# Eight-layer adjacency network: column scales moved to GpSimd and a rearranged load stage

### What does this kernel compute?

```python
h = relu(layernorm(x))
z = h
for W in (W1, W2, W3, W4, W5, W6):        # 256>128, 128>128, 128>64, 64>128, 128>128, 128>256
    z = relu(adj @ (z @ W))
x = x + z
h = relu(layernorm(x))
a = adj + eye
d = a.sum(1) ** -0.5
x = x + relu((d[:, None] * a * d[None, :]) @ h @ W7)
```

### What was edited?

The scale of a column is computed on GpSimd instead of VectorE. It no longer masks the exponent bits: it multiplies by 2^23 + 1 and subtracts, which rounds the value to one bit, and the reciprocal of that power of two is an integer subtraction from a constant. The first block comes as two loads of half its columns. Five warming products (two and three) are put behind the first two transposes. The mean is subtracted rather than its negative added. ScalarE's copy of the fourth piece's transposes moves behind the sums of block 2, and the copies of the last two pieces go to VectorE. The bound of layer 1 takes W1's largest entry (times D) instead of the largest entry of the product with W1. On TensorE the fourth piece's product with W1 goes ahead of the weights' norms, and the last two blocks' row sums go behind other products.

```diff
-            load_columns(0)
+            sp.dma_start(ring[:, 0, 0:N // 2], adj_t[0:P, 0:N // 2]).then_inc(left_in, 16)
+            sp.dma_start(ring[:, 0, N // 2:N], adj_t[0:P, N // 2:N]).then_inc(row_in[0], 16)
...
+            def column_scale(c):                                    # GpSimd
+                c = slice(c, c + 1)
+                pool.wait_ge(abs_done, c.stop)
+                nc.gpsimd.tensor_scalar(colz[:, c], rowsum[:, c], TINY, TO_HALF, ALU.max, ALU.mult)
+                pool_then(nc.gpsimd.tensor_scalar(colk[:, c], rowsum[:, c], TINY, TO_HALF * ONE_BIT, ALU.max, ALU.mult))
+                pool_then(nc.gpsimd.tensor_tensor(colz[:, c], colk[:, c], colz[:, c], ALU.subtract))
+                pool_then(nc.gpsimd.tensor_tensor(ainv[:, c], colk[:, c], colz[:, c], ALU.subtract))
+                nc.gpsimd.tensor_tensor(ascale[:, c].bitcast(I32), mirror[:, :], ainv[:, c].bitcast(I32),
+                                        ALU.subtract).then_inc(a_scale, 1)
+            deviations(0)
+            deviations(1)
+            for c in range(NC):
+                column_scale(c)
+                if c in (0, 1, 5, 9):
+                    deviations({0: 2, 1: 3, 5: 4, 9: 5}[c])
...
                 column_sums(c + 1)                                  # ScalarE
                 if c == 0:
                     hT_copy(2)
+                if c == 1:
+                    hT_copy(3)
                 high_halves(c)
...
-                if c in (0, 5, 9):
-                    hT_copy({0: 3, 5: 4, 9: 5}[c])
...
-                step(nc.vector.tensor_scalar(t16[:, a:b], mv[:, a:b, 0], -1.0, None, ALU.mult))
...
-            def column_scale(c):                                    # VectorE
-                c = slice(c, c + 1)
-                dve.wait_ge(abs_done, c.stop)
-                step(nc.vector.tensor_scalar(colz[:, c], rowsum[:, c], TINY, TO_HALF, ALU.max, ALU.mult))
-                step(nc.vector.tensor_scalar(ainv[:, c].bitcast(I32), colz[:, c].bitcast(I32), EXPONENT, None,
-                                             ALU.bitwise_and))
-                nc.vector.reciprocal(ascale[:, c], ainv[:, c]).then_inc(a_scale, 1)
+            def hT_taken(p):
+                a, b = pieces[p]
+                dve.wait_ge(hT_mm, p + 1)
+                nc.vector.tensor_copy(hT[:, a:b, :], work01[:, 0:(b - a) * D].rearrange(
+                    "p (c f) -> p c f", c=b - a)).then_inc(hT_done, 1)
...
             def diagonals(g):
+                dve.wait_ge(a_scale, (g + 1) * CG)
...
-                nc.vector.tensor_reduce(bnd[:, h:h + 1], z1_h[h], AX.XY, ALU.max, apply_absolute_value=True)
+            def w1_maximum():
+                dve.wait_ge(w_first, 16)
+                nc.vector.tensor_reduce(red[:, 2:3], W1, AX.XY, ALU.max, apply_absolute_value=True)
...
             transposes(0)                                           # TensorE
+            keep_warm(2, 2)
             first_z(0)
             transposes(1)
+            keep_warm(3, 2)
             columns(0)
...
             columns(2)
+            first_z(3)
             weight_norm_products()
-            first_z(3)
             columns(3)
...
             last_columns((2,), (12, 13))
-            row_sums((14, 15))
             small_a(1, 0)
             last_columns((2,), (14, 15))
+            row_sums((14, 15))
             tab_rows(3)
```

More of the change, by code:

```diff
@@ L34 @@
 EXPONENT = 0x7F800000
+MIRROR = 0x7F000000
 TINY = 1e-30
@@ L38 @@
 EPS = 1e-5
+ONE_BIT = 2.0 ** 23 + 1.0
 def adjacency_net(nc, x, adj, adj_t, w1, w2, w3, w4, w5, w6, w7, out):
@@ L84, in adjacency_net @@
         rowsum = sb("rowsum", [P, NC], F32)
+        colk = sb("colk", [P, NC], F32)
         colz = sb("colz", [P, NC], F32)
@@ L115, in adjacency_net @@
         s6 = sb("s6", [P, 1], F32)
+        mirror = sb("mirror", [P, 1], I32)
         spare = sb("spare", [P, CG], F32)
@@ L163, in adjacency_net @@
         row_in = [sem(f"row_in{s}") for s in range(CG)]
+        left_in = sem("left_in")
         w_first = sem("w_first")
@@ L273, in _, with pool_then, deviations @@
                                     pattern=[[-1, P]], channel_multiplier=1).then_inc(consts, 1)
-            pool.wait_ge(consts, 3)
-            for p, (a, b) in enumerate(pieces):
+            nc.gpsimd.memset(mirror[:, :], MIRROR).then_inc(consts, 1)
+            pool.wait_ge(consts, 4)
+            pool_steps = [1]
+            def pool_then(ins):
+                pool_steps[0] += 1
+                ins.then_inc(pool_step, 1)
+                pool.wait_ge(pool_step, pool_steps[0])
+            def deviations(p):
+                a, b = pieces[p]
                 pool.wait_ge(ln_var, p + 1)
                 nc.gpsimd.tensor_tensor(rstd[:, a:b], var[:, a:b], half[:, a:b], ALU.pow).then_inc(ln_pow, 1)
-            nc.gpsimd.partition_all_reduce(spare[:, 0:1], half[:, 0:1], P, RMAX).then_inc(pool_step, 1)
-            pool.wait_ge(pool_step, 2)
+            def column_scale(c):
[13 more added lines that the diff above has]
+                    deviations({0: 2, 1: 3, 5: 4, 9: 5}[c])
+            pool_then(nc.gpsimd.partition_all_reduce(spare[:, 0:1], half[:, 0:1], P, RMAX))
             pool.wait_ge(red_done, 1)
@@ L293, in _ @@
             nc.gpsimd.tensor_tensor(spare[:, :], half[:, 0:CG], half[:, 0:CG], ALU.mult).then_inc(pool_step, 1)
-            pool.wait_ge(pool_step, 3)
+            pool.wait_ge(pool_step, pool_steps[0] + 1)
             nc.gpsimd.tensor_tensor(spare[:, :], spare[:, :], half[:, 0:CG], ALU.pow).then_inc(pool_step, 1)
@@ L311, in column_sums @@
             def column_sums(c):
+                if c == 0:
+                    act.wait_ge(left_in, 16)
                 act.wait_ge(row_in[c % CG], 16 * (c // CG) + 16)
@@ L512, in centred @@
                 for c in range(a, b):
-                    last = nc.vector.tensor_scalar(h_c[c // CG % 2][:, c % CG, :], xs[:, c, :], t16[:, c:c + 1], 0.0,
-                                                   ALU.add, ALU.max)
+                    last = nc.vector.tensor_scalar(h_c[c // CG % 2][:, c % CG, :], xs[:, c, :], mv[:, c, 0:1], 0.0,
+                                                   ALU.subtract, ALU.max)
                 last.then_inc(xm_done, 1)
@@ L525, in z1_scaled @@
                 last.then_inc(z1_ready, 1)
-            def column_scale(c):
-                c = slice(c, c + 1)
-                dve.wait_ge(abs_done, c.stop)
-                step(nc.vector.tensor_scalar(colz[:, c], rowsum[:, c], TINY, TO_HALF, ALU.max, ALU.mult))
-                step(nc.vector.tensor_scalar(ainv[:, c].bitcast(I32), colz[:, c].bitcast(I32), EXPONENT, None,
-                                             ALU.bitwise_and))
-                nc.vector.reciprocal(ascale[:, c], ainv[:, c]).then_inc(a_scale, 1)
+            def hT_taken(p):
+                a, b = pieces[p]
+                dve.wait_ge(hT_mm, p + 1)
+                nc.vector.tensor_copy(hT[:, a:b, :], work01[:, 0:(b - a) * D].rearrange(
+                    "p (c f) -> p c f", c=b - a)).then_inc(hT_done, 1)
             def low_halves(c):
@@ L551, in diagonals @@
                                         ALU.mult).then_inc(diag_ready, 1)
-            def z1_maximum(h):
-                nc.vector.tensor_reduce(bnd[:, h:h + 1], z1_h[h], AX.XY, ALU.max, apply_absolute_value=True)
+            def w1_maximum():
+                dve.wait_ge(w_first, 16)
+                nc.vector.tensor_reduce(red[:, 2:3], W1, AX.XY, ALU.max, apply_absolute_value=True)
             def z_maximum(l, width):
@@ L612, in own_maxima @@
                 nc.vector.tensor_reduce(red[:, 1:2], ainv[:, :], AX.X, ALU.max)
-                nc.vector.tensor_tensor(red[:, 2:3], bnd[:, 0:1], bnd[:, 1:2], ALU.max)
                 dve.wait_ge(r_mm, 5)
@@ L622, in bounds @@
                 step(nc.vector.tensor_scalar(K[:, 2:3], K[:, 7:8], cnorm[:, 2:3], redm[:, 2:3], ALU.mult, ALU.mult))
-                step(nc.vector.tensor_scalar(bnd[:, 2:3], K[:, 2:3], TINY * TO_HALF, None, ALU.max))
+                step(nc.vector.tensor_scalar(bnd[:, 2:3], K[:, 2:3], float(D), TINY * TO_HALF, ALU.mult, ALU.max))
                 take_scale(2)
@@ L645, in _ @@
             centred(2)
-            column_scale(0)
             z1_scaled(1)
-            column_scale(1)
             ln_stats(3)
             centred(3)
+            w1_maximum()
             z1_scaled(2)
             for c in range(NC - 2):
-                if c == 4:
+                if c == 5:
                     diagonals(0)
-                if c == 6:
+                    hT_taken(4)
+                if c == 7:
                     diagonals(1)
-                if c == 10:
+                if c == 9:
+                    hT_taken(5)
+                if c == 11:
                     diagonals(2)
@@ L662, in _ @@
                     z1_scaled(c // 4 + 3)
-                    if c == 6:
-                        z1_maximum(0)
                 low_halves(c)
@@ L668, in _ @@
```

(10 more changed lines are left out.)

### What does the profiler show before the change?

One profiled execution on the slowest core, in us unless ns is written; L12 is line 12 of the kernel. 1 busy time (PEld: TensorE's weight loads), 2 busy tenths in 40 slices (PEclk: granted clock), 3 DMA queues, 4 the chain that ended last, 5 costly groups with the idle time before them and its releaser, 6 DMA issues.

```text
span 382.5 us, 4959 instructions
## 1 busy us (share of the span) xinstructions
PE 370.5 (97%) x1848; PEld 187.4 (49%) x1850; DVE 158.2 (41%) x383; ACT 152.1 (40%) x187; POOL 17.7 (5%) x29
## 2 busy tenths in 40 slices
PE   6989999899999999999999999999999999999995
PEld 5544545355455454544454444445554555555552
DVE  3579998788310041241232532036644311310212
ACT  3599899962322453343330000031334420410401
POOL 2101010000000000000003001011001000000000
PEclk9899999999999999999999999999999999999999
DMA  7957675602355546423200000000000010010101
GB/s 256 381 187 272 234 259 222 219 27 68 154 219 219 219 141 215 195 110 118 103 0 2 0 0 1 2 0 0 2 0 0 3 55 2 0 55 2 55 2 55
DMA packets 10178, 38.76 MB, mean 101 GB/s; under 512 B 944, under 2 KB 6064, under 8 KB 6064
## 3 DMA queue, kind: packets, MB, share of 16 engines
q1 hardware_dynamic: 10160, 38.51, 28.0%
HBM read 36.41 MB, written 2.10 MB: 101 GB/s over the span
## 4 chain that ended last, share of the span: by engine, by line
PE 89%; DVE 4%; DMA 3%; ACT 2%; issue 1%; SPq 0%; DVEq 0%; POOL 0%; ACTq 0%
PE acc L937 18%; PE acc L938 18%; PE acc L939 18%; PE acc L890 11%; PE acc L963 6%; PE acc L966 3%; PE acc L977 3%; DMA ring<-in_adj_t 3%; PE work L884 2%; DVE at_lo L541 1%; PE acc L1014 1%; PE work L997 1%; ACT at_hi L323 1%; PE work L1108 1%; PE work L986 1%
## 5 line engine op out<-in xcount | busy, mean ns | idle before, releaser
L937 PE MATMUL acc<-at_lo,z_hi 128*128 128x512 f16 (+1 forms) x256 | 97.0, 379 | 0.0
L938 PE MATMUL acc<-at_hi,z_lo 128*128 128x512 f16 (+1 forms) x256 | 97.0, 379 | 0.0
L939 PE MATMUL acc<-at_hi,z_hi 128*128 128x512 f16 (+1 forms) x256 | 97.0, 379 | 0.0
L939 PEld LDWEIGHTS acc<-at_hi,z_hi 128*128 128x128 f16 x256 | 25.1, 98 | 30.2
L541 DVE SCALAR_TENSOR_TENSOR at_lo<-ring,ascale,at_hi 128x2048 f16<-128x2048 f32 x16 | 37.6, 2348 | 3.7 <-ACT at_hi L323 3.7
L937 PEld LDWEIGHTS acc<-at_lo,z_hi 128*128 128x128 f16 x256 | 25.2, 99 | 28.1 <-issue 0.7
L938 PEld LDWEIGHTS acc<-at_hi,z_lo 128*128 128x128 f16 x256 | 25.1, 98 | 27.9 <-issue 0.3
L890 PE MATMUL acc<-ring,z_hi 128*128 128x512 f32 x64 | 30.7, 627 | 1.3 <-DMA ring<-in_adj_t 1.1
L323 ACT ACTIVATE at_hi<-ring,ascale 128x2048 f16<-128x2048 f32 x16 | 31.8, 1990 | 0.1
L890 PE MATMUL acc<-ring,z_lo 128*128 128x512 f32 x64 | 29.4, 597 | 1.7 <-DMA ring<-in_adj_t 1.6
L963 PE MATMUL acc<-at_hi,z_hi 128*128 128x512 f16 x128 | 30.8, 380 | 0.0
(11 more groups left out here) (188 smaller groups left out, 382.3 us busy)
## 6 DMA issues: line engine op xcount, KB each, us to landing
ring<-in_adj_t SPq DMA_DIRECT2D x16, 1024.0 KB, 4.9
ring<-in_adj SPq DMA_DIRECT2D x16, 1024.0 KB, 4.8
xs<-in_x SPq DMA_DIRECT2D x3, 512.0 KB, 10.6
out<-xs SPq DMA_DIRECT2D x3, 512.0 KB, 2.9
xs<-in_x SPq DMA_DIRECT2D x2, 256.0 KB, 4.7
w7s<-in_L_gnn_W SPq DMA_DIRECT2D x1, 256.0 KB, 2.9
out<-xs SPq DMA_DIRECT2D x1, 256.0 KB, 2.2
out<-xs SPq DMA_DIRECT2D x2, 128.0 KB, 2.0
```

The costliest lines, as they stand in the source:

```text
L937: nc.tensor.matmul(out_, zh, b, start=first, stop=False)
L938: nc.tensor.matmul(out_, zl, a, start=False, stop=False)
L939: return nc.tensor.matmul(out_, zh, a, start=False, stop=last)
```

### How fast was the old version?

| | before |
|---|---|
| time, median of 3 | 382.31 us |
| the profiled execution's own time | 384.3 us |
| its span | 382.5 us |
| TensorE busy | 370.5 us (97%) |
| VectorE busy | 158.2 us (41%) |
| ScalarE busy | 152.1 us (40%) |
| GpSimd busy | 17.7 us (5%) |
| column sums (L316), mean of one pass | 1902 ns |
| high halves (L323), mean of one pass | 1990 ns |
| low halves (L541), mean of one pass | 2348 ns |

### Faster or slower?

Run time went up by 0.59%.

The changed kernel takes 385.51 us (median of 8 runs, 384.66 to 386.77) where the kernel before, timed beside it, takes 383.27 us (8 runs): the ratio is 1.0059, with a 95% interval of 1.0036 to 1.0082. It became slower by 0.6%; the profiled execution took 385.86 us.

A forecast was written before the change was run, and what follows sets the result against it. It took TensorE as nearly always at work in the load stage, ScalarE, VectorE and DMA almost as long; about 5 us won at 75.57 less 1.7 given back, some 3.3 us net, gave 379.0 us, range 377.2 to 380.9.

The forecast's parts named there:

- About 2.2 us from the first block, by a higher clock and a load in halves: Start of load stage: warming products and the left half landing first shorten TensorE's first-block hole, giving back about 2.2 us.
- About 2 us from other products in TensorE's wait for the weights' absolute values: Before the fourth block's products: TensorE does other products in its 1.70 us wait at 25.37, about 2 us.
- The last block 5 us sooner, and the gain survives: Wait of 1.55 us at 75.57: ScalarE loses two copies and an early wait, last block lands some 5 us sooner.
- the 1 us allowed for that: End of load stage: last column scale as a GpSimd chain, with the first bank's evacuation behind it, costs about 1 us.
- Up to 1 us more for the row sums: End of load stage: moved row sums make the bound and VectorE's work up to the evacuation later, up to 1 us.
- Slower if each small GpSimd operation costs 0.56 us and ScalarE stalls on each block: Column scales: GpSimd chains over 3 us stall ScalarE 1 us on some 14 blocks, about 392 us; chance of slower 0.05.

### Why was the prediction wrong?

It forecast 379.0 us with 0.90 for faster; the kernel takes 385.51 us, above the range of 377.2 to 380.9.

**The main cause.** From the first product with W2 to layer 2 (the tail of the load stage) the kernel takes 11.73 us instead of 8.15. That is 3.58 us more, where its median is 2.2 us above that of the kernel before. The scale of layer 2's input waits for a bound, and the change delays the bound twice. The last two blocks' row sums go behind other products. And GpSimd, busy with column scales to the end, does its first all-reduce only then, an idle one, with a wait of 5.64 to 5.80 us ahead of it, and the all-reduce of the bound behind it. In the changed kernel the row sums' maximum ends at 84.03 us and the idle all-reduce at 83.01, so taking away one leaves the other. A longer hole ahead of the first product with W2, 3.01 us, also lets TensorE's clock fall, and four products take 3.15 us instead of 1.88. With the row sums put back alone the kernel took 384.67 us, with the scales back on VectorE alone 384.39, with both 381.51, and there the tail is 8.15 us again.

**About 2.2 us from the first block, by a higher clock and a load in halves: the size was read from an execution that was not the typical one.** The profiled execution of the kernel before took 384.3 us and its median was 382.31; both stood in the table. Of its 50 executions timed beside the experiments, 34 had a mean granted clock of 1.0 and took 382.5 us in the median, and 16 had 0.996 and took 384.5. In an execution of the kernel before with one wait added late in GpSimd's program, the clock held at the start and the second block's products began at 13.41 us, in the changed kernel at 13.37. So against the median the runs show nothing that this term could win, and the warming products bought what an execution without them had too. The load in halves won nothing either: the first products begin at 8.72 us instead of 8.13, behind the warming products. All 8 timed executions of the changed kernel had a clock of 0.994 to 0.996, and in its trace the fall lies in the tail.

**About 2 us from other products in TensorE's wait for the weights' absolute values: right.** The fourth block's products start at 24.48 us instead of 27.66, and 1.2 us of these 3.18 were there at the third block.

**The last block 5 us sooner, and the gain survives: the first half was nearly right, the second not.** The products come 4.07 us sooner. But what follows needs ScalarE's sums of that block, and ScalarE starts them only 2.77 us sooner (73.46 instead of 76.23). From 67.29 us on it works without a gap, and ahead of that it had waited 1.68 us for GpSimd; with all scales on VectorE and the row sums put back it starts at 73.30, since the blocks then land later. From the start of that pass to the end of the last scale it is 3.37 us where it was 2.56 (76.83 and 78.79), because GpSimd's chain takes 1.29 us; the 1 us allowed for that was about right. The first product with W2 comes 1.83 us sooner (78.21 instead of 80.04), and TensorE waits the rest. TensorE's arrival was counted where the evacuation ended last. Beside a typical execution of the kernel before even those 1.83 us are gone. From layer 2 to the end the profiled executions of the two kernels take 294.3 and 294.2 us. An execution of the kernel before that takes 382.5 us has a span of 380.6 us, so by an estimate from these figures it starts layer 2 at about 86.3 us and, with a tail of 8.15, its first product with W2 at about 78.2, where the changed kernel starts it too.

**Up to 1 us more for the row sums: too small, and the step for GpSimd's all-reduce was missing.** With the scales on VectorE and the clock up, the moved row sums alone lengthen the tail by 1.93 us: they cost 0.61 us in the stretch they were moved into, which was not counted, and leave a hole of 1.01. That the idle all-reduce moved behind the last scale stands in the order of the new GpSimd program and was not followed up; in the kernel before, its 5.62 us of waiting were harmless because they lay at 56 to 62 us, when GpSimd had nothing else to do.

**Slower if each small GpSimd operation costs 0.56 us and ScalarE stalls on each block: not what happened.** They cost 0.19 to 0.23 us, and up to 2.54 where VectorE's passes for the low halves (2.35 us each) and a product right behind one held them up. ScalarE waited for GpSimd twice, 0.82 and 1.68 us. With GpSimd scaling only blocks 0 to 13 and the row sums put back, the runs at a clock of 0.998 or more took 381.16 us; with all scales on VectorE and the row sums put back it was 381.51. Those stalls cost nothing that shows there, for with the scales on VectorE ScalarE waits for blocks instead (5.6 us against 2.3).

What stays open: how much of the changed kernel's loss is the clock alone. Ten warming products in the hole ahead of the first product with W2 kept it up and won only 0.8 us, because the bound was late by then anyway. With the row sums put back alone, two of ten executions had a clock of 1.0 and took 385.1 us, no less than the other eight (383.71 to 384.83). Why the clock falls in some executions and not in others is not shown either.

### What carries over to other kernels?

Where several chains meet at the end of a stage, follow each one to what it releases: the engine that arrives sooner wins only as much as the latest of them. A wait hidden in an engine's idle time (a first use, a warm-up) becomes a cost when that engine is given work to the end, so look for it in the diff before counting the engine as free. And when the profiled execution is slower than the median, find what is slow in it before counting its removal as a gain.

### What did the runs show of the hardware?

- GpSimd's small operations that started inside a low half of VectorE, an operation with two inputs in SBUF, ended only behind it. Operations of 0.19 us took 2.17 (18.79 to 20.96) and 2.15 us (64.57 to 66.72), each ending 0.04 to 0.05 us behind VectorE's low half. The Trainium skill, "SBUF — State Buffer", section "Who interferes with whom", says that such a VectorE instruction contends with a GpSimd instruction that reads SBUF, and calls the ports that the two engines share an exclusive lock; the trace agrees.
- GpSimd's first all-reduce after other operations has 5.62 to 5.94 us of waiting ahead of it that no wait in its program explains, in every run where GpSimd came to it straight from other work. Where GpSimd stood at an added wait for the last scale instead, for 22.95 us, the all-reduce began 0.14 us after that scale. On the way back, the power at 207.22 us of the kernel before has 6.78 us ahead of it. The Trainium skill, "GPSIMD Engine Reference", section "2.1 Instruction dispatch", puts about 6 us on the first call to newly loaded code, with no instruction of its own in the profile; the first all-reduce agrees with that, and the 6.78 us on the way back suggest that the wait comes again with each change of kind.
- TensorE's clock fell to the lower of its two levels behind holes of 1.5 to 3.0 us in some executions and not in others. Behind a hole of 1.70 us, which the kernel before has ahead of its products for the weights' norms, 16 products took 2.05 us in one execution and 3.56 in another, where the mean granted clock from 24 to 30 us was 0.72. Behind 1.50 us, with GpSimd scaling only blocks 0 to 13, four products took 3.07 us; behind 1.26 us, with all scales on VectorE, 1.88. With ten warming products ahead of the first product with W2 they took 1.88.
